# A graph network of two layers: in every 14th group of the first layer one tile of source rows comes by 128 register-addressed row copies from SP instead of one POOL gather

## What was changed

In groups 25, 39, 53 and so on to 403, 28 groups in all, POOL gathers tiles 0 to 2 only. The fourth tile's 128 rows come from SP: it loads four node numbers into registers from a small on-chip table, then issues one copy of a single 384-byte row for each, 128 in a row, into one of two new buffers. A tile may be loaded once the ReLU of the row group two before it (28 groups back) is done. ACT takes the ReLU of such a group in two instructions, one for the three tiles and one for the fourth. SP stores the node chunks' tables between the tiles, at group `last_group(c) + 30` of its order.

```diff
+ROW_FIRST, ROW_STEP = 25, 14
+ROW_TILES = max(0, (NG - 2 - ROW_FIRST) // ROW_STEP + 1)
+ROW_LOAD = 4
...
+def row_tile(g):
+    if g < ROW_FIRST or (g - ROW_FIRST) % ROW_STEP or (g - ROW_FIRST) // ROW_STEP >= ROW_TILES:
+        return None
+    return (g - ROW_FIRST) // ROW_STEP
+
+def gathered(g):
+    return G - 1 if row_tile(g) is not None else tiles_of_group(g)
...
+                def load_single_rows(g):
+                    i = row_tile(g)
+                    if i >= 2:
+                        sp.wait_ge(s_relu, g - 2 * ROW_STEP + 1)
+                    for lo in range(0, P, ROW_LOAD):
+                        nodes = nc.values_load_multi_w_load_instructions(
+                            single_i[0:1, i, lo:lo + ROW_LOAD], engines=[SP_ENGINE], min_val=0, max_val=NT * P - 1,
+                            skip_runtime_bounds_check_because="ids are node numbers")[1]
+                        for k in range(ROW_LOAD):
+                            sp.dma_start(single[lo + k:lo + k + 1, i % 2, :], x[bass.ds(nodes[k], 1), :]
+                                         ).then_inc(s_single[i % 2], 16)
+
+                for i in range(ROW_TILES):
+                    t = (ROW_FIRST + i * ROW_STEP) * G + G - 1
+                    sp.dma_start(single_i[0:1, i, :], ids[t:t + 1, 0:P]).then_inc(s_single_i, 16)
                 for g in range(RE):
                     load_edges(g)
+                sp.wait_ge(s_single_i, 16 * ROW_TILES)
+                sp.nop(nofuse=True)
+                for g in range(NG):
+                    if row_tile(g) is not None:
+                        load_single_rows(g)
+                    for c in range(NC):
+                        if last_group(c) + 30 == g:
+                            store_tables(c)
                 for c in range(NC):
-                    store_tables(c)
+                    if last_group(c) + 30 >= NG:
+                        store_tables(c)
...
-                    gather(g, g % R0, xr, x, s_row[g % R0])
+                    gather(g, g % R0, gathered(g), xr, x, s_row[g % R0])
...
-                    b, r, n = g % 2, g % R0, tiles_of_group(g)
-                    act.wait_ge(s_row[r], 16 * G * (g // R0) + 16 * n)
+                    b, r, n, i = g % 2, g % R0, gathered(g), row_tile(g)
+                    act.wait_ge(s_row[r], 16 * sum(gathered(k) for k in range(r, g + 1, R0)))
...
-                    nc.scalar.activation(ps_relu[b][:, 0:n, :], xr[:, r, 0:n, :], ACT.Relu).then_inc(s_relu, 1)
+                    last = nc.scalar.activation(ps_relu[b][:, 0:n, :], xr[:, r, 0:n, :], ACT.Relu)
+                    if i is not None:
+                        act.wait_ge(s_single[i % 2], 16 * P * (i // 2 + 1))
+                        last = nc.scalar.activation(ps_relu[b][:, n, :], single[:, i % 2, :], ACT.Relu)
+                    last.then_inc(s_relu, 1)
```

More of the change, by code:

```diff
@@ L98, in build @@
         src_i = sb("src_i", [P, NG * G], I32)
+        single = sb("single", [P, 2, D])
+        single_i = sb("single_i", [1, ROW_TILES + 1, P], I32)
         rel = sb("rel", [P, NG, G])
@@ L187, in build @@
         s_row = [sem(f"s_row{r}") for r in range(R0)]
+        s_single_i = sem("s_single_i")
+        s_single = [sem(f"s_single{b}") for b in range(2)]
         s_relu = sem("s_relu")
@@ L439, in _, with gather @@
                       channel_multiplier=0).then_inc(s_const, 1)
-            def gather(g, r, to, table, s):
-                for u in range(tiles_of_group(g)):
+            def gather(g, r, n_tiles, to, table, s):
+                for u in range(n_tiles):
                     n = TAIL_ROWS if g * G + u == ET - 1 else P
@@ L450, in _ @@
             for g in range(R0):
-                gather(g, g, xr, x, s_row[g])
+                gather(g, g, gathered(g), xr, x, s_row[g])
             pool.wait_ge(s_src[1], 16)
@@ L461, in _ @@
                         pool.wait_ge(s_sum1, g - PACE + 1)
-                    gather(g, g % R1, rows, key_value, s_row1[g % R1])
+                    gather(g, g % R1, tiles_of_group(g), rows, key_value, s_row1[g % R1])
                 pool.nop(nofuse=True)
```

## The computation

```python
def _L0_gnn_ref(feat, src, dst, W, b):
    m = jax.nn.relu(feat[src]) + EPS
    logits = BETA * m
    seg_max = jax.ops.segment_max(logits, dst, num_segments=N)
    ex = jnp.exp(logits - seg_max[dst])
    denom = jax.ops.segment_sum(ex, dst, num_segments=N)
    a = ex / denom[dst]
    msg = jax.ops.segment_sum(a * m, dst, num_segments=N)
    return (feat + msg) @ W + b
...
x = _layernorm(x + _L0_gnn_ref(x, src, dst, L0_gnn_W, L0_gnn_b), axis=-1)
x = _layernorm(x + _L1_gnn_ref(x, edge_index, edge_attr_96, ...), axis=-1)
```

## Where the time went without the edit

| what | before |
|---|---|
| time, median of 3 runs | 4202.75 us (4201.16 to 4203.73) |
| the profiled execution's own time | 4203.67 us |
| its span | 4201.9 us |
| POOL busy | 3152.6 us (75%) |
| PE busy | 2820.1 us (67%) |
| DVE busy | 2275.7 us (54%) |
| ACT busy | 881.3 us (21%) |

### One profiled run, no edit

How to read it: one execution, slowest core, us unless ns; L and a number is a source line. 1 busy time by engine, 2 the same in 40 slices (tenths; PEclk the granted TensorE clock), 3 DMA queues, 4 the chain that set the end, 5 groups by cost and what they waited for, 6 DMA issues and landing times.

```text
span 4201.9 us, 46754 instructions
## 1 busy us (share of the span) xinstructions
PE 2820.1 (67%) x13152; PEld 2510.1 (60%) x13152; DVE 2275.7 (54%) x5592; ACT 881.3 (21%) x1962; POOL 3152.6 (75%) x3330
## 2 busy tenths in 40 slices
PE   3555555555555555555578887878877888777777
PEld 3444444544444444444467877777767777776777
DVE  6444444444444444444556666666666665666666
ACT  2222222222222222222311111111111111111111
POOL 7777777777777777777677777777777777777776
PEclk8666676666766666666676667677677666677776
DMA  4222222222222222222144455545555555444554
GB/s 111 46 46 46 51 46 46 46 51 46 45 46 51 46 46 46 46 51 46 45 130 133 134 132 137 132 133 135 135 134 134 133 136 134 133 134 134 136 133 111
DMA packets 290211, 383.69 MB, mean 91 GB/s; under 512 B 154078, under 2 KB 196735, under 8 KB 289951
## 3 DMA queue, kind: packets, MB, share of 16 engines
q0 software_dynamic: 132864, 251.83, 25.4%
q1 hardware_dynamic: 157087, 128.81, 10.4%
HBM read 360.62 MB, written 19.72 MB: 91 GB/s over the span
## 4 chain that ended last, share of the span: by engine, by line
POOL 60%; issue 27%; PE 10%; DVE 1%; DMA 1%; ACT 0%; DVEq 0%
POOL rows L444 60%; PE banks L529 9%; DMA rows<-in_x,src_i 1%; PE banks L507 1%; DVE xmax L818 0%; PE banks L482 0%; ACT banks L675 0%; PE banks L490 0%; PE banks L592 0%; ACT qkv L659 0%; DVE banks L841 0%; DMA rows<-key_value,src_i 0%; DVE onehot L808 0%; PE banks L561 0%; PE banks L498 0%
## 5 line engine op out<-in xcount | busy, mean ns | idle before, releaser
L444 POOL DMA_INDIRECT rows<-key_value,src_i x1661 | 1576.7, 949 | 527.5 <-issue 506.1
L444 POOL DMA_INDIRECT rows<-in_x,src_i x1661 | 1574.5, 948 | 506.8 <-issue 494.2
L529 PE MATMUL banks<-ex,onehot 128*128 128x192 f32 x3322 | 1013.0, 474 | 877.1 <-issue 872.7
L529 PEld LDWEIGHTS banks<-ex,onehot 128*128 128x128 f32 x3322 | 847.0, 282 | 1031.9 <-issue 1020.8
L592 PE MATMUL banks<-onehot,vals 128*104 128x64 f32 x3322 | 560.5, 335 | 421.8 <-DVE vals L990 420.5
L592 PEld LDWEIGHTS banks<-onehot,vals 128*104 128x104 f32 x3322 | 515.3, 244 | 544.0 <-DVE vals L990 541.5
L921 DVE SCALAR_TENSOR_TENSOR ex<-banks,ex 128x384 f32<-128x384 f32 x416 | 230.2, 553 | 1060.4 <-ACT ex L682 1060.3
L561 PE MATMUL banks<-we_sb,ea 97*128 97x96 f32 x3322 | 613.0, 348 | 0.0
L561 PEld LDWEIGHTS banks<-we_sb,ea 97*128 97x128 f32 x3322 | 596.6, 268 | 0.0
L984 DVE TENSOR_TENSOR prod<-rows,banks 128x384 f32<-128x384 f32 x416 | 229.8, 552 | 643.0 <-DMA rows<-key_value,src_i 628.3
L572 PE MATMUL banks<-qw,onehot_t 128*128 128x192 f32 x1664 | 513.4, 450 | 2.7 <-DMA qw<-query 2.4
(11 more groups left out here) (106 smaller groups left out, 1460.6 us busy)
## 6 DMA issues: line engine op xcount, KB each, us to landing
ea<-in_edge_t SPq DMA_DIRECT2D x415, 192.0 KB
rows<-in_x,src_i POOLq DMA_INDIRECT x1661, 2.5
rows<-key_value,src_i POOLq DMA_INDIRECT x1661
qw<-query SPq DMA_DIRECT2D x832, 24.0 KB
key_value<-qkv SPq DMA_DIRECT2D x24, 400.0 KB, 3.1
x<-in_x SPq DMA_DIRECT2D x7, 672.0 KB, 7.4
query<-qkv SPq DMA_DIRECT2D x24, 192.0 KB, 3.5
out<-outs SPq DMA_DIRECT2D x24, 192.0 KB, 3.4
```

What stands on the lines that cost most here:

```text
L444: pool.indirect_dma_start(out=to[0:n, r, u, :], out_offset=None, in_=table, in_offset=bass.IndirectOffsetOnAxis(ap=src_i[0:n, g * G + u:g ...
L529: last = nc.tensor.matmul(ps_sum0[b], onehot[:, r, u, :], ex[:, b, u, :], start=u == 0, stop=u == n - 1)
```

## On the chip

New time over old: 1.0251, so slower.

The kernel takes 4308.59 us (median of 8 runs, 4306.34 to 4310.16) against 4202.68 us before: the ratio is 1.0251, with a 95% interval from 1.024 to 1.0262, so the change costs 105.9 us. The profiled execution took 4298.84 us, with a span of 4297.1 us; it is some 10 us shorter than the median, so the trace shows 95.2 us of the loss (spans of 4297.1 and 4201.9 us), not its last 10 us.

What follows compares the result with a forecast made beforehand. The prediction took POOL's gathers to bound the first layer, with SP keeping up: 4202.75 less 35 us for 28 gathers gives 4168, plus a few us for waits, 4170 us; 8 in 10 between 4160 and 4270 us.

Steps and rivals of the forecast that it cites:

- POOL bounds the first layer: First layer: 1661 back-to-back gathers at 1.253 us make about 2081 us; 28 fewer save 35.1 us, all on the path.
- ACT's second ReLU falls into slack: First layer, 28 groups: ACT's extra instruction falls into slack, so it adds no time of its own.
- SP may spend 0.538 us per row: SP, first layer: 128 copies per 14 groups of 68.9 us allow 0.538 us per row, register loads included.
- A row costs about 0.50 us: SP's row: copy 0.40 to 0.45 us, move 0.03, register load share some 0.03; about 0.50 us, just inside the budget.
- The way named to the other side: SP, first layer: row copies cost like query loads, 0.58 us; last tile 140 us late, end 4310 us; slower had 0.32.
- The chances: Whole kernel: faster 0.63, within 0.2% 0.05, slower 0.32, beside a range of 8 in 10 from 4160 to 4270 us.

## Looking back

### Why the prediction was wrong

The main cause of the measured slowdown is SP's issue rate: it spends 0.571 us per row, and with its stores of the node chunks 74.5 us per tile of 128 rows, where POOL's pace leaves 68.9 us for the 14 groups between two such tiles (0.538 us per row). So from tile to tile SP falls behind, and the whole first layer runs at SP's speed: 4308.59 us against 4202.68 us. With only the register load changed from four to eight numbers the row costs 0.518 us and the kernel takes 4161.55 us against 4197.23 us before on the same chip.

- POOL bounds the first layer, and each gather taken from it is worth 1.25 us, 35.1 us for 28: right. With eight numbers per load the gain was 35.7 us, and with two rows per copy 34.7 us.
- ACT's second ReLU falls into slack, and the small copies disturb nothing else: right. The ReLU is 0.25 us in 28 groups, POOL's gather instructions went from 948 to 946 ns, and the kernel with eight numbers per load, which has all 3584 copies and the second ReLU, has the whole gain.
- SP may spend 0.538 us per row: a little too much, since POOL's 68.9 us were shared out over the rows alone and the chunk stores on the same queue, 1.4 us per tile, were left out. With a tile in every 15th group this bound would be 0.577 us per row, and 0.571 us would fit; yet ACT waited 38.1 us in all and the kernel was 21.8 us faster, not 32.5. With one in every 16th group ACT waited for none, and the kernel was 29.2 us faster.
- A row costs about 0.50 us: wrong, and this is the step that failed. It was put together as 0.40 to 0.45 us for the copy, 0.03 for the move and 0.03 for the register load. The copy was overrated by about 0.2 us: it took 0.227 us. The load was underrated more than fourfold: 0.557 us for four numbers, 0.139 us per row. A second register instruction of 0.037 us and some 0.12 us of gaps between SP's instructions were not in the sum at all. The errors partly cancelled, which is luck, and what was left, 0.07 us too little, was twice the margin of 0.038 us.
- Rows to size two of these terms were to be had in the trace of the kernel before. Its second layer loads four numbers at once on SP; the instructions of line 282 on SP's sequencer:

```profile
L282 SPq TENSOR_LOAD <-base x104: 293/300/323, 2105.1 to 4154.2; - x104
```

- 0.30 us for four is 0.075 us per row, which alone, with the same guess for the copy, gives 0.51 to 0.56 us. And the eight query loads whose durations the prediction used start from 2105.6 to 2110.2 us, 0.657 us apart; the copy (0.538) and the move (0.029) leave 0.09 us per copy for gaps and a second register instruction. Either row puts the bound inside the estimate.
- The way named to the other side, a row at 0.58 us, SP as the limit and an end at 4310 us: this is what happened, at 0.571 us and 4308.59 us. The reason given for it, a row copy as dear as a query load of 0.48 us and more, was not the one that held; copy, load and gaps together are as dear as that. That the time fits within 2 us is in part luck: its 140 us, 3584 rows at 0.04 us, leave out the stores and SP's early start. By the trace SP fell 28 x (74.5 - 68.9) = 157 us behind, less the 13 us by which its first tile was early (ready at about 123.5 us, read at 136.6), an estimate of 144 us. ACT read the last tile at 2135.1 us, and at 1990.6 us with eight numbers per load, 144.5 us apart.
- The chances did not fit the range: slower had 0.32 with a time of 4310 us, but the range of 8 in 10 ended at 4270 us, and so left out the prediction's own rival.

The Trainium skill, page "DMA: Bandwidth & Descriptors", section "Latency and other measured facts", gives a register load (`tensor_load`) a floor of about 600 ns and says that the compiler unrolls it fourfold to amortize it. The median of 0.557 us for the load of four is near that. The 0.300 us in the second layer is half of it, so here it is no floor. That it pays to spread a load's cost agrees with the runs: 0.139 us per row with four numbers, 0.098 with eight.

### What to carry to other kernels

When work moves from the bottleneck to an idle sequencer, that sequencer gets a deadline, and what counts is start to start, not the duration of the main instruction: the register loads, the moves and the unrecorded gaps were 0.344 of 0.571 us here. What the sequencer does besides, here 1.4 us of stores per tile, comes off the deadline. A producer that is 8% too slow (74.5 us against 68.9) on one tile in 56 made the whole layer wait, since in-order consumers turn it into the common pace. If the estimate comes within a tenth of the bound, change the ratio (a tile in 16 groups, not 14) or the cost per item (eight numbers per load) before relying on it. Where the rows wanted lie next to one another, small items are best made fewer: two rows per copy halved SP's time for the same bytes, 36.75 us per tile for 73.05.

### What the runs showed of the hardware

- A copy of one 384-byte row with its offset in a register is 0.226 us long on SP's sequencer and one of two rows 0.237 us; the query loads of 64 such rows in the second layer are 0.47 to 0.59 us. So the duration grows with the rows, but from a lower base than the prediction had read out of those loads.
- A register load of four numbers takes 0.557 us and one of eight 0.782 us, so 0.056 us for each further number. A load of four takes 0.300 us in the second layer. The copies right in front of the first layer's loads are only part of the 0.26 us between them. In the kernel with two rows per copy SP stood idle for 25 us, and the load behind that pause took 0.468 us, the next twelve of the same tile, right behind row copies, 0.558 us:

```profile
L391 SPq TENSOR_LOAD <-single_i x1: 468/468/468, 1030.0 to 1030.0; - x1
...
L391 SPq TENSOR_LOAD <-single_i x12: 545/558/573, 1032.3 to 1057.9; - x12
```

- So some 0.09 us go with the copies in front. The other 0.17 us are open; the second layer's loads too stand right behind a copy, at 2608.3 us 0.04 us behind the end of one of edge features, and took 0.30 us.
- Between the instructions of a row SP's sequencer shows nothing for some 0.12 us, with four numbers per load and with eight. Adding up the durations of its instructions gave less than four fifths of its time.
- The 3584 copies did not lengthen POOL's gather instructions: 948 ns before, 946 ns after.
